# Two attention layers' masks: products of TensorE on the scores, or 0/1 factors of GpSimd on the exponentials

**Trace summary.** How to read it: one execution, slowest core, us unless ns; L and a number is a source line. 1 busy time by engine, 2 the same in 40 slices (tenths; PEclk the granted TensorE clock), 3 DMA queues, 4 the chain that set the end, 5 groups by cost and what they waited for, 6 DMA issues and landing times.

```text
span 1052.3 us, 20934 instructions
## 1 busy us (share of the span) xinstructions
PE 987.8 (94%) x7521; PEld 642.0 (61%) x7521; DVE 753.2 (72%) x2756; ACT 569.3 (54%) x1452; POOL 87.8 (8%) x132
## 2 busy tenths in 40 slices
PE   2869989999999999999999999999999999999996
PEld 1536667656665667656765666566765676566553
DVE  2375766779678886988688967887688866485443
ACT  1436433867457654767266745765466724652541
POOL 0111010101011100110010101110011000000000
PEclk9979989999999999999999999999999998999998
DMA  7020110002000200020000200020002000000000
GB/s 213 1 76 2 50 32 2 1 17 66 2 6 17 67 1 2 7 82 2 1 7 17 66 1 7 16 67 1 2 7 76 2 2 6 2 1 2 6 1 6
DMA packets 12509, 24.65 MB, mean 23 GB/s; under 512 B 4413, under 2 KB 9118, under 8 KB 10870
## 3 DMA queue, kind: packets, MB, share of 16 engines
q1 hardware_dynamic: 12406, 23.31, 7.4%
HBM read 22.12 MB, written 1.18 MB: 22 GB/s over the span
## 4 chain that ended last, share of the span: by engine, by line
PE 64%; DVE 23%; issue 6%; ACT 5%; SPq 1%; DVEq 0%; POOL 0%; DMA 0%; POOLq 0%; ACTq 0%
PE ps L695 6%; PE ps L817 6%; PE ps L797 5%; PE ps L986 5%; PE ps L798 4%; PE ps L707 3%; PE ps L909 3%; PE ps L744 3%; PE ps L898 3%; PE ps L730 3%; PE ps L713 2%; PE ps L891 2%; PE ps L747 2%; PE ps L608 2%; DVE q_terms L446 1%
## 5 line engine op out<-in xcount | busy, mean ns | idle before, releaser
L986 PE MATMUL ps<-hide,ident_b 128*128 128x303 bf16 x1241 | 187.2, 295 | 2.7 <-DVE neg_top L1387 2.7
L986 PEld LDWEIGHTS ps<-hide,ident_b 128*128 128x128 bf16 x1241 | 116.5, 98 | 54.4 <-issue 10.3
L1180 ACT ACTIVATE pr<-ps 128x512 f32<-128x512 f32 x160 | 86.8, 594 | 33.6 <-PE ps L898 31.8
L1084 ACT ACTIVATE probs<-sc,neg_top 128x208 f32<-128x208 f32 (+1 forms) x128 | 56.7, 443 | 82.0 <-DVE neg_top L1387 81.5
L522 POOL TENSOR_TENSOR rstd<-var_e,cst 128x2 f32<-128x2 f32 x32 | 22.4, 699 | 745.6 <-DVE var_e L1272 745.6
L1094 ACT ACTIVATE probsT<-ps 128x384 f32<-128x384 f32 x96 | 47.0, 490 | 64.5 <-PE ps L730 64.4
L1387 DVE CUSTOM_DVE_ANT_0 sc<-ps,cst 128x208 f32<-128x208 f32 (+1 forms) x128 | 44.0, 344 | 44.9 <-PE ps L713 35.9
L797 PE MATMUL ps<-xfT,w 128*128 128x256 f32 x224 | 72.7, 407 | 0.3 <-DVE hid L1444 0.3
L1130 ACT ACTIVATE th<-ps 128x256 f32<-128x256 f32 x112 | 42.3, 383 | 49.9 <-PE ps L798 48.3
L798 PE MATMUL ps<-xfT,w 128*128 128x256 f32 x224 | 67.7, 384 | 0.0
L1377 DVE TENSOR_TENSOR got<-ps,rank_turn 96x512 f32<-96x512 f32 x96 | 65.3, 680 | 2.2 <-PE ps L695 2.1
(11 more groups left out here) (268 smaller groups left out, 2033.1 us busy)
## 6 DMA issues: line engine op xcount, KB each, us to landing
hot_low<-idx_dram SPq DMA_DIRECT2D x8, 1024.0 KB, 4.8
hot_high<-idx_dram SPq DMA_DIRECT2D x8, 512.0 KB, 7.0
hot_first<-idx_dram SPq DMA_DIRECT2D x8, 384.0 KB, 3.2
w<-in_w SPq DMA_DIRECT2D x3, 896.0 KB
xa<-in_x SPq DMA_DIRECT2D x8, 128.0 KB, 6.6
out<-fin SPq DMA_DIRECT2D x8, 128.0 KB, 1.8
cst<-in_consts SPq DMA_DIRECT2D x1, 570.0 KB
wpj<-in_wpj SPq DMA_DIRECT2D x1, 352.0 KB
```

Of the source, the lines that this page charges most:

```text
L986: nc.tensor.matmul(ps[:, bank, free:free + 3 * n], ident_b[:], hide[:, 0, None, 0:n].broadcast_to([P, 3, n]), start=True, stop=True)
L1084: nc.scalar.activation(probs[:, u % 2, 0:n], sc[:, u % 2, 0:n], ACT.Exp, bias=neg_top[:, u % 2:u % 2 + 1], scale=-1.0, accum_out=total[:, ...
L1180: nc.scalar.activation(pr[:, i % PRS, :], ps[:, C0 + i % 2, :], ACT.Exp, scale=SCALE1)\
```

**Starting point.**

| | before |
|---|---|
| median of 3 runs, us | 1048.74 (1047.98 to 1056.74) |
| profiled execution, us | 1054.05 |
| its span, us | 1052.3 |
| PE busy, us | 987.8 (94%) |
| DVE busy, us | 753.2 (72%) |
| ACT busy, us | 569.3 (54%) |
| POOL busy, us | 87.8 (8%) |
| chain that ended last | PE 64%, DVE 23%, issue 6%, ACT 5% |
| mean granted TensorE clock | 0.98 |

**Reference program.**

```python
def sdpa(q, k, v, mask):                       # 16 heads of 8, keys and values of 4 groups
    scores = jnp.einsum('bhqd,bhkd->bhqk', q, k) / np.sqrt(HD).astype(np.float32)
    scores = jnp.where(mask, scores, jnp.float32(-1e+30))
    probs = jax.nn.softmax(scores, axis=-1)
    return jnp.einsum('bhqk,bhkd->bhqd', probs, v)
# global layer: mask = i >= j;  local layer: mask = (i - j >= 0) & (i - j < 32)
```

**Modification.** The mask product and its tile `hide` go. For every two diagonal blocks GpSimd multiplies their exponentials in place by the 0/1 mask, one product of 128 partitions x 1,024 float32, 64 in all, and the values of a diagonal group wait for it. The fillers read the identity instead of `hide`. The orders of TensorE, ScalarE, VectorE and GpSimd are made anew: TensorE's has 1,277 f and 136 t (1,116 and 125 before), GpSimd's 96 l (32 before). Between the rows' last query pieces, in the repeating part, it has 93 f and 20 t a row (83 and 17 before); after the last query piece of all, 498 fillers (392 before).

```diff
+def hidden(a, n):
+    own = [qt == kt for _, qt, kt in blocks(0) + blocks(1)]
+    return sum(own[:first(a) + KV * (n + 1)]) // 2
+
+HIDDEN = hidden(1, 1)
...
-        hide = sb("hide", [P, 2, P], BF)
...
+        hide_ok = signal("hide_ok", HIDDEN)
...
# gpsimd, later(r), after the rsqrt of each layer a
+                    for i, (g, qt, kt) in enumerate(blocks(a)):
+                        if qt == kt and i % 2 == 0:
+                            pool.wait_ge(e_ok.sem, e_ok.at(r, first(a) + i + 2))
+                            mine = pr[:, i % PRS:i % PRS + 2, :].rearrange("p b (h q) -> p (b h) q", h=GH)
+                            nc.gpsimd.tensor_tensor(mine, mine, c(("causal", "local")[a])[:, None, :]
+                                                    .broadcast_to([P, 2 * GH, P]), ALU.mult).then_inc(hide_ok.sem, 1)
+                            yield
...
# tensor, scores(i)
-                        last = nc.tensor.matmul(ps[:, C0 + k, :], kT[...], qT[...], start=True,
-                                                stop=(qt != kt), skip_group_check=True)
-                        if qt != kt:
-                            last.then_inc(s_ps.sem, 1)
-                    for k, (g, qt, kt) in enumerate(pair):
-                        if qt == kt:
-                            nc.tensor.matmul(ps[:, C0 + k, :], ident_b[:], hide[:, a, None, :].broadcast_to([P, GH, P]),
-                                             start=False, stop=True, skip_group_check=True).then_inc(s_ps.sem, 1)
+                        nc.tensor.matmul(ps[:, C0 + k, :], kT[...], qT[...], start=True,
+                                         stop=True).then_inc(s_ps.sem, 1)
...
# tensor, values(n)
-                    pe.wait_ge(e_ok.sem, e_ok.at(r, first(a) + KV * n + KV))
+                    if qt == kt:
+                        pe.wait_ge(hide_ok.sem, hide_ok.at(r, hidden(a, n)))
+                    else:
+                        pe.wait_ge(e_ok.sem, e_ok.at(r, first(a) + KV * n + KV))
...
# tensor, fill
-                                     hide[:, 0, None, 0:n].broadcast_to([P, 3, n]), start=True, stop=True)
+                                     ident_b[:, None, 0:n].broadcast_to([P, 3, n]), start=True, stop=True)
...
# vector, at the start
-            for a, name in enumerate(("causal", "local")):
-                V.tensor_scalar(hide[:, a, :], c(name), 30000.0, -30000.0, ALU.mult, ALU.add)
...
# ORDER of PE, ACT, DVE and POOL: other strings
```

More of the change, by code:

```diff
@@ L890, in scores @@
                     for k, (g, qt, kt) in enumerate(pair):
-                        last = nc.tensor.matmul(ps[:, C0 + k, :], kT[heads_rows(g), g // 2, kt * P:(kt + 1) * P],
-                                                qT[heads_rows(g), g // 2, :, qt * P:(qt + 1) * P], start=True,
-                                                stop=(qt != kt), skip_group_check=True)
-                        if qt != kt:
-                            last.then_inc(s_ps.sem, 1)
-                    for k, (g, qt, kt) in enumerate(pair):
-                        if qt == kt:
-                            nc.tensor.matmul(ps[:, C0 + k, :], ident_b[:], hide[:, a, None, :].broadcast_to([P, GH, P]),
-                                             start=False, stop=True, skip_group_check=True).then_inc(s_ps.sem, 1)
+                        nc.tensor.matmul(ps[:, C0 + k, :], kT[heads_rows(g), g // 2, kt * P:(kt + 1) * P],
+                                         qT[heads_rows(g), g // 2, :, qt * P:(qt + 1) * P], start=True,
+                                         stop=True).then_inc(s_ps.sem, 1)
                 def values(n):
@@ L1621 @@
     "PE": (
[L1622 to L1646, removed]
+        "effefffffffffffffffffffffffffffffeffffeeffffffffffffffffffffffffffffffffffffffffffffefffeeqtteffffff"
@@ new lines @@
+        "fffffeqqqttteffffffffffqqqtttttttffffffffqqqqqqqqqeqqqqeeqqeqqeqqqqqqqeffffeeqqqqqffffffffffeqeeqqqe"
+        "qqeqqqqefffffqqqqqffffffffffffqqqqqfffffffqqqqqfffqqqqqffffffffffffffffffffffeqqqqteefffffqffffqffff"
+        "ffffqqefffeeeqqeeqqqqeeqqqeqeqqqeeqqeqeqeqeqeqeeqqqqqeqeqqeqeqeqeqqelqqlqqqqeqfffffffffffffffffqqqqq"
+        "feeqqqqlqqqqlqlqelfffffffeqelqqeqqelfqqqllqllqlqqqeqfllqffffqlfffffqqllttttttltttlffqqqttttttttfffff"
+        "fffffffffffffffffffffffeqqeeqfffffefqqqeeqleqllqqqqfflqqqleqelqqleeleelqeeqqeeqlleeqelqeeqelelqeleqq"
@@ new lines @@
+        "qeqleqellqqeqqlqqeefffffffqqqqqfffqqqqffffffffffffffqfffeqeeqqqelqefllqqqlqlqelqqqqllqqqllqqltffffff"
+        "ffffffffqffffqllqqlttttttttttttltttlfffffffffffeqqleeqleffqqqeefffffffffffffefffffffffqqqqttttlfffff"
+        "fffffffqqqqqeleqqqeelqeqqelelqeqleelqeeqelelqeqqellellelqleqqqeqleqellqqeqqlqqeefffffffqqqqqfffqqqqf"
+        "fffffffffffffqfffeqeeqqqelqefllqqqlqlqelqqqqllqqqllqqltffffffffffffffqffffqllqqlttttttttttttltttlfff"
+        "ffffffffeqqleeqleffqqqeefffffffffffffefffffffffqqqqttttlffffffffffffqqqqqeleqqqeelqeqqelelqeqleelqee"
@@ new lines @@
+        "qelelqeqqellellelqleqqqeqleqellqqeqqlqqeefffffffqqqqqfffqqqqffffffffffffffqfffeqeeqqqelqefllqqqlqlqe"
+        "lqqqqllqqqllqqltffffffffffffffqffffqllqqlttttttttttttltttlfffffffffffeqqleeqleffqqqeefffffffffffffef"
+        "ffffffffqqqqttttlffffffffffffqqqqqeleqqqeelqeqqelelqeqleelqeeqelelqeqqellellelqleqqqeqleqellqqeqqlqq"
+        "eefffffffqqqqqfffqqqqffffffffffffffqfffeqeeqqqelqefllqqqlqlqelqqqqllqqqllqqltffffffffffffffqffffqllq"
+        "qlttttttttttttltttlfffffffffffeqqleeqleffqqqeefffffffffffffefffffffffqqqqttttlffffffffffffqqqqqeleqq"
@@ new lines @@
+        "qeelqeqqelelqeqleelqeeqelelqeqqellellelqleqqqeqleqellqqeqqlqqeefffffffqqqqqfffqqqqffffffffffffffqfff"
+        "eqeeqqqelqefllqqqlqlqelqqqqllqqqllqqltffffffffffffffqffffqllqqlttttttttttttltttlfffffffffffeqqleeqle"
+        "ffqqqeefffffffffffffefffffffffqqqqttttlffffffffffffqqqqqeleqqqeelqeqqelelqeqleelqeeqelelqeqqellellel"
+        "qleqqqeqlqllqqlqqqqtttttfffffffffqqqqqfffqqqqqffffffffffffffffffffffqqqqqlfqqqllqlqqlqqqlqqllqqqtllq"
+        "lfqffffffffffqllfffffflefffeeelffffleelffffleefffefeffffffffffffffffffffffffffffffffffffleelleelfele"
@@ new lines @@
+        "felffffelelleeellleleffflffflffffffffffffffffffffffffffflfffllffffffffflffffffffffffffffffffffffffff"
+        "fffffffffffffffffffffffffffffffffffffffffffffffffffffffffffffffffffffffffffffffffflffffffllfffffflff"
+        "fffffflfffffffflfffffffffffffffllffffffffffllflfffffffffffffffffffffffffffllfflffffffflffflfffflfffl"
+        "fffffffffffffffffffffffffffffffffffffffffffffffffffffffffffffffflffffffllffffffflfffflfffffffflfffff"
+        "ffflfffffffffffffffllfffffffffffffffffffffffffflllfflffffffflffflffffffffffffffffffffffffffflfffl"
@@ L1647 @@
     ),
     "ACT": (
[L1649 to L1657, removed]
+        "eeeeeeeeeeeqeqeqqqqqeeqqqeeqqeeqeqeeqqeeeeqqqeeqeeqeqeqqqqqqqqqeeqqeeqeeqqqeeeeqqeeqqeeqqeeqqeeqeqee"
@@ new lines @@
+        "eqeqqqqqeqeleqlqqlqqeleqqeelqlqeelleelqqeqlelqllllqllllqqqqllqlqeeqleeqqeeleqqeeleqlqqlqlleqellqllee"
+        "leelleeqeeeeqeqlqleqeelllqqeeqqqleelqqeeleeqeqlqlqllqellllqqlllqllqllqqeelqeeqleeqlqelqeeleqqlqqqeeq"
+        "eqeleqelellelleqelleeelllqqlqleqeelllqqeeqqqleelqqeeleeqeqlqlqllqellllqqlllqllqllqqeelqeeqleeqlqelqe"
+        "eleqqlqqqeeqeqeleqelellelleqelleeelllqqlqleqeelllqqeeqqqleelqqeeleeqeqlqlqllqellllqqlllqllqllqqeelqe"
+        "eqleeqlqelqeeleqqlqqqeeqeqeleqelellelleqelleeelllqqlqleqeelllqqeeqqqleelqqeeleeqeqlqlqllqellllqqlllq"
@@ L1658 @@
+        "llqllqqeelqeeqleeqlqelqeeleqqlqqqeeqeqeleqelellelleqelleeelllqqlqleqeelllqqeeqqqleelqqeeleeqeqlqlqll"
+        "qellllqqlllqllqllqqeelqeeqleeqlqelqeeleqqlqqqeeqeqeleqelellelleqelleeelllqqlqlqlllqqqqqlqlqlqqqlqqll"
+        "lqllqllqlllqllqllqeeeeleelleeleelleeleelelleelllllllllllllllllllllllllllllllllllllllllllllllllll"
     ),
     "DVE": (
-        "eeeeeqqeeqeqeqeqeqeqeeeeeqeqqqeeqqqeqeqqqeqqqeqqeqqqeeqeqqeqeqqeqeqqeqeqqeeqeqqqeqeeqqqqeeeeqeqeeeqe"
-        "qeeqeqqeeeeeqqqeeeeqeqqeqqqeeqeqqeeqeqleqeqllqqqlqqlqeqqleqleqqeqeqeqeqeeqqeeqlqeleeeqllqqeqllqeeqlq"
@@ L1662 @@
[L1662 to L1666, removed]
@@ L1667 @@
-        "leqelqqeeeeqeqeeeeeeeeleeqeeleeqqqeeqeqeeqlleelqeqqlllqlqqllqeqqlqleqqllqelqqleqeqqeeeqeqqeeqlqeleee"
-        "qllqqeqllqeeqlqlqelqeqqleqelqqeeeeqeqeeeeeeeeleeqeeleeqqqeeqeqeeqllqeqqlqqqlllqlqqllqqqllqllqqllqqqq"
-        "qqqqlqlqlleeeelleelleeeeeleleeeleeeeeeeleleelleleeelllllllllllllllllllllllllllllllll"
+        "eeeeeqqeeqeqeqeqeqeqeeeeeqeqqqeeqqqqqeqeqqqeqeqqeqqqeeqeqqeeqeqqeqeqqeqeqqeeqeqqqeqeqqqqeeeeqeqeeeqe"
+        "qeeqeqqeeeqqeqeeeeqeqqeeqqqeeqeqqeeqeqleqeqllqqqlqqlqeqqleqleqqqeqqeeqeqqeeqeqeleleqllqqeqelqleqeeql"
@@ new lines @@
+        "qlqeqqleqlqqelqeeqqeeeeeeeeeeeeqqqeeleeeeqeqleqelleleqeqqeelllqlqqllqeqqlqleqqllqelqqleqeqqeeqeqqeeq"
+        "eqeeeleqlqqeqlleqeqlqlelqlqeqqleqeqqeeeeqeeqeqeleeeleeqeqeqeeeeqeqleleqlleleqeqqeelllqlqqllqeqqlqleq"
+        "qllqelqqleqeqqeeqeqqeeqeqeeeleqlqqeqlleqeqlqlelqlqeqqleqeqqeeeeqeeqeqeleeeleeqeqeqeeeeqeqleleqlleleq"
```

(8 more changed lines are left out.)

**Outcome.** The kernel now needs 2.9% more time.

| | before | after |
|---|---|---|
| median, us | 1052.74 (1047.98 to 1056.84, 4 runs) | 1085.01 (1079.91 to 1086.08, 4 runs) |
| profiled execution's span, us | 1052.3 | 1084.3 |
| PE busy, us | 987.8 | 1002.7 |
| DVE busy, us | 753.2 | 774.6 |
| POOL busy, us | 87.8 | 222.7 |

After is to before as 1.0293 to 1 (95% interval 1.026 to 1.0327): slower, and outside the range that I gave. The table's last row is TensorE's idle time.

The account below looks back on a forecast made before the run. TensorE was taken as the bound where the change acts: 38.8 us of mask products removed against 26.0 us of fillers added, net -12.8 us, 1048.7 to 1036. It predicted 1037 us, range 1022 to 1055.

Parts of the forecast that it names:

- the masks and fillers were to give 12.8 us: On TensorE over the whole run: masks removed less fillers added, net -12.8 us, from 1048.7 to 1036 us.
- TensorE bounds a row, so its period is the sum of its slots: In the repeating rows: TensorE, busy 129.5 of 131 us, sets the period as the sum of its slots.
- nearly 3 us less than before: Each row between its neighbours: loses 16 masks (4.85 us), gains 13 fillers (2.0 us), nearly -3 us a row.
- VectorE could lose time to GpSimd's accesses: On VectorE, busy 105 of 131 us: it could lose time to GpSimd's accesses; no size given.
- Mask products, 38.8 us off TensorE: On TensorE: removing 128 mask products takes off 38.8 us.
- 172 fillers, 26.0 us: On TensorE: the new order adds 172 filler products at 0.151 us each, 26.0 us.
- The end grows by about 11 us: After the last row's query work: 106 more fillers (16 us) against masks gone (about 5 us), about 11 us longer.
- the 10 to 15 that I gave: Last row's four masked groups: each waits some 7 us for two GpSimd products, partly overlapped, 10 to 15 us.
- GpSimd's product takes 3.0 to 3.7 us: On GpSimd: each of 64 products of 128x1024 takes 3.0 to 3.7 us, 24 to 30 us a row.
- The other side, as I put it: TensorE waits 0.8 us more at each of 32 groups, 26 us, ending at 1062 us; slower by over 1%: 0.17.

**Why the prediction was wrong.**

The kernel was forecast at 1037 us and took 1085.01 (1.0293 times before, interval 1.026 to 1.0327). The main cause is one that I named and gave no price: VectorE's scalings and casts from SBUF to SBUF, and its arithmetic on two inputs in SBUF, were held until the GpSimd product of 128x1024 that they met had ended, 22 of 24 in the kernel after. There 16 scalings of probabilities of 0.33 us ended 0.12 us behind a product, up to 2.12 us long, and the products held VectorE for 25 us in all. TensorE, which takes its work in a fixed order, stood 14.9 us for the scalings alone (0.6 us before). The kernel after with only 64 of each product's 1,024 columns multiplied took 1060.69 us, 1.0063 times before (1.0028 to 1.0098); the kernel before with the same 64 products on data that nobody reads took 1080.74, 1.0275 times before. The miss of 48 us has a second part of 19: without the holds the masks and fillers were to give 12.8 us, and with the short products the kernel was 5.9 us slower than before, not faster.

The traces show which instructions are held, not through what. The longest scaling in the kernel after took 2.12 us, the longest cast 1.71 and the longest instruction with two inputs in SBUF 2.21; the two that met a product and were not held had begun 0.23 and 0.27 us before it. Those with a PSUM operand were not held (at most 0.42 us for 256 columns, 0.69 for 512), nor were the searches on SBUF (MAX8, 0.36 us at most). Nor was the scaling that also writes its sum: with that form the longest was 0.431 us and the kernel took 1073.4 us.

Point by point:

- **TensorE bounds a row, so its period is the sum of its slots.** This is the step that failed. TensorE was busy 112.5 of 114.05 us in a row because fillers filled its waits, and VectorE, busy 92.6 us, stood close behind. A scaling held to 2.12 us left TensorE idle for 1.77 us: after the change a row had 112.0 us of work in 115.9 us, where I had forecast nearly 3 us less than before.
- **"VectorE could lose time to GpSimd's accesses": named, and left out of the sum.** It was the largest term, 24.3 us between the medians with short and with whole products. Two executions at nearly the same mean clock show where such a loss lies: with short products 1054.2 us at 0.982, with whole products on data that nobody reads 1080.3 us at 0.979; TensorE's idle time makes 21.8 us of the 26.1 and its busy time 4.3. It could have been priced from the kernel before: 13 of its 128 scalings took 0.54 to 0.61 us in place of 0.27 or 0.33, each ending 0.07 or 0.12 us behind a rotation product of GpSimd.
- **Mask products, 38.8 us off TensorE: too large.** Two of them take 0.44 us from the start of the first to the next product in 38 of the 64 pairs (0.54 in the others), 0.22 us each, some 28 us in all; one lasts 0.384 us and the second starts 0.23 us after the first, so the busy time counts tails that the next product overlaps. Leaving them out of the kernel before, with nothing in their place, gave 9.3 us (ratio 0.9912). TensorE's idle time rose by 9.2 us there; where the rest of the 28 us went is open.
- **172 fillers, 26.0 us.** Inside a run of them the starts are 0.13 us apart, so 22.4 us is what they cost where TensorE would otherwise be at work, and where it would wait they cost nothing: 106 of them taken out at the end gave no time. With short products the new order won 9.4 us up to the eighth row's output product, where I had forecast nearly 3 us a row, and lost 11.4 us in the stretch behind it.
- **The end grows by about 11 us.** It did: 133.7 us against 122.8. With 106 fillers fewer it was 135.6 us, so they do stand for waits. The groups of the last row waited 13.9 us for their products, within the 10 to 15 that I gave, though two products took 4.0 us and not 7.
- **GpSimd's product takes 3.0 to 3.7 us.** It took 2.00 us, and so the term was mis-sized; 256 columns in the rotation's patterns were no guide for 1,024 plain ones. The error was in the favourable direction and did not help.
- **The other side, as I put it: the products come late and TensorE stands at each group.** Its size, 26 us, came near the measured loss by luck, as the mechanism was another: with the products made on data that nobody reads, and the values waiting for the exponentials alone, the kernel took 1084.11 us, as slow as after.

Left open is how held time becomes lost time. With the products beside the kernel before the holds on VectorE come to 33 us and the loss is 26 us; in the kernel after they come to 25 us. No run separates one held instruction from another, but for the scalings, whose other form brought back 11.6 us.

**What to carry to other kernels.**

An engine with spare time isn't free to use: GpSimd was busy for 8% of the span, and 64 products of 2.00 us more on it cost the kernel before 26 us. Before work goes to GpSimd, list which VectorE instructions of the kinds that were held here (scalings and casts from SBUF to SBUF, and arithmetic on two inputs in SBUF) run while it does, and count each meeting with a product like these as up to its whole length (here 2.12 us for a scaling of 0.33). Look first whether the trace before has such meetings already: here it had 13 stretched scalings (0.54 to 0.61 us). Where TensorE is kept busy by fillers, its busy share says nothing on how much slack the others have; look at the engine behind it (VectorE, here busy for 92.6 of 114.05 us). And price a product to be removed by the distance between starts, not by its busy time, or leave it out alone: here 38.8 us of busy time were worth 9 us.

**What the runs showed of the hardware.**

- A held VectorE instruction ends a little behind the GpSimd instruction, by an amount that goes with its own form: 0.12 us for scalings of 208 columns (16 of 16), 0.07 us for scalings of 96 (6 of 6, in the kernel before), 0.03 us for products and casts of 16, 0.22 us for an instruction with two inputs of 192. A product of 128x16 that takes 0.161 us took 1.919 us.
- MAX8, FIND_INDEX8 and MATCH_REPLACE8 on SBUF alone were not held, in 48 meetings of the kernel after (0.36 us at most, with and without a product).
- GpSimd's powers of -0.5 (128x2, 0.69 us) held no scaling: six of the kernel after met one and nothing else, and took 0.33 us at most.
- Where scaling and product started together (475.95 us), the scaling was the one held; one that had begun 0.23 us earlier ran through in 0.33 us. With the products beside the kernel before, four that had begun 0.10 us earlier ran through, and one with a head start of 0.03 us was held and lasted 2.15 us; with the other form of the scaling, a cast with a head start of 0.02 us ran through. Up to 0.03 us it went either way.
- A GpSimd product of two float32 operands took 308 ns for 64 columns and 1,996 ns for 1,024, 1.76 ns a column between them.
- The mean granted clock differs between executions of one kernel, and the time with it: thirteen executions of the kernel before lay between 1048.95 us at 0.984 and 1061.49 us at 0.971. So two single traces of one kernel can lie 12.5 us apart.
